# First graph layer: four windows of a chunk summed in one PSUM bank and added to the node sums at once

## The chip, the cores and the metric

The program runs on one core of a Trainium2 chip. The metric is the device time of one execution in microseconds (us), lower is better. A profile of one execution shows what each engine did: PE (TensorE, matmuls), PEld (its weight loads), DVE (VectorE), ACT (ScalarE), POOL (GpSimd, which here issues the gathers) and SP (SyncE, which issues the plain transfers). A letter q behind an engine's name stands for its sequencer: the part that reads the engine's instructions, waits on semaphores, loads registers and hands work to the engine.

## The reference

A graph of 100,000 nodes with 32 features and 50,000 edges, sorted by their target node `dst`. The part that matters here is the first of two blocks, three layers that each replace a node's features by the mean over its incoming edges:

```python
cnt = segment_sum(ones, dst, num_segments=N)
denom = maximum(cnt, 1.0)[:, None]
scale = 1.0 / (num_layers + 1)
final = x * scale
for _ in range(num_layers):                       # 3 layers
    summed = segment_sum(x[src], dst, num_segments=N)
    x = summed / denom
    final = final + x * scale
```

Behind it stand a layer norm of `x + final`, an edge network over `src` and `dst` with its two segment sums, a node network and a second layer norm.

## The kernel before

The 50,000 edges, padded to 50,176, are cut into 98 chunks (`NCH`) of 512 edges; a chunk is 4 tiles (`U`) of 128 edges, one edge to a partition. Nodes are counted in blocks of 128; `node_sums[p, b, :]` holds the sums of node 128 b + p, 32 floats each (`D`). As the edges are sorted by target, the 128 edges of a tile point into a window of 4 blocks (`WB`) that begins at the tile's base block, `base_row[tile]`, known only on the chip.

The function `front()` holds four steps that matter. First DVE, ACT and PE prepare indices and a short list of the edges whose source has itself incoming edges (up to 332 us of the profile). Then come the three layers, as one loop over n = 0 to 3·98-1, with k the layer (0, 1, 2) and c the chunk. Layer k = 0 works on all 4 tiles of a chunk; layers 1 and 2 work on 2 tiles of the short list (`CW`), with windows of 8 blocks (`WC`), for sources without incoming edges have a mean of zero.

For each chunk of layer 0:

- POOL issues 4 gathers (L436), each fetching 128 rows of `x` into a tile of a ring of 65 chunks. It begins these gathers at the very start of the program and needs a free place of the ring, nothing else.
- ACT makes three of the four one-hot matrices `lanes` (which of the 128 lanes the target is) by three squares (L1066) and one rectifier (L1071), waiting before the latter until PE is done with the chunk before the last (`summed`). Every second chunk it also clears a group of 16 blocks of `node_sums` (L1089).
- DVE runs `products(n)`: the fourth one-hot matrix (L735), then `spread` (L737), the gathered rows times the weight 1/degree, placed into the 4 block columns of the window: 128 x 512. Then `adds(n-1)`: it loads the four bases of the chunk before into registers (L748) and adds four times 128 columns of the PSUM bank to `node_sums` at the register's place (L755), each addition waiting for the one before, since windows overlap.
- PE waits for lanes, spread and the additions of the chunk before the last (its bank, of two), and issues four float32 matmuls of 128 columns, one per tile (L899); each stands in the trace as two weight loads and two matmuls.
- SP stores finished groups of 16 blocks as `means[0]` (L978), with a store of zeros beside each (L980), and copies gathered rows to `rows0` (L937).

Before the first gather of layer 1 POOL waits until all groups of `means[0]` are stored (L454 is its gather line there). The order on each engine is the order in which the code issues; nothing reorders it. The loop on DVE is

```python
for n in range(3 * NCH):
    k, c = divmod(n, NCH)
    products(n)
    ...
    if c:
        adds(n - 1)
    if c == NCH - 1:
        adds(n)
```

`added_by` turns (layer, chunks) into the count of additions that the semaphore `added` has then seen; PE, DVE and SP wait by it. `flag` chooses at run time between the short way (`edges_fast`) and a general one; `bads` collects the conditions that rule the short way out.

Of the kernel before, what the change touches and what calls it, by code (L numbers as in the profile page):

```python
# [14 lines left out]
P = 128  # L15
U = 4
# [72 lines left out]
def gnn(nc, x, src, dst, edge_attr, W1f, b1f, W2f, b2f, W1b, b1b, W2b, b2b, W1n, b1n, W2n, b2n, out):  # L89
# [19 lines left out]

    CW = 2  # L110
# [49 lines left out]
    with ExitStack() as ctx:  # L160
        scope = [ctx]

        def sb(name, shape, dt=F32):
            return ctx.enter_context(nc.sbuf_tensor(name, shape, dt))
# [30 lines left out]
        node_sums = sb("node_sums", [P, NBLK + WC, D])  # L195
# [36 lines left out]
        def front():  # L232


            with ExitStack() as lctx:
# [9 lines left out]
                def carve(shape, dt=F32, size=4):  # L245

                    n = shape[1] * (shape[2] if len(shape) == 3 else 1)
                    words = -(-n * size // 32) * 8
                    t = scratch[:, taken[0]:taken[0] + words]
                    taken[0] += words  # L250
                    assert taken[0] <= (NBLK + WC - SCRATCH) * D
                    t = (t if dt == F32 else t.bitcast(dt))[0:shape[0], 0:n]
                    return t.rearrange("p (a b) -> p a b", a=shape[1]) if len(shape) == 3 else t
# [20 lines left out]
                top, bads, bad = carve([P, 3]), carve([P, 3]), carve([P, 1])  # L274
# [30 lines left out]
                base_c_row = tmp("base_c_row", [1, CTILES], I32)  # L305
                lane_no, one = tmp("lane_no", [P, P]), tmp("one", [P, 1])
# [54 lines left out]
                def group_of(g):  # L361
                    return node_sums[:, g * GB:min((g + 1) * GB, NBLK + WC), :]

                def tiles_of(k):
                    return CW if k else U

# [7 lines left out]
                def added_by(k, chunks):  # L374

                    return sum(tiles_of(j) * NCH for j in range(k)) + tiles_of(k) * chunks
# [17 lines left out]
                with nc.Block() as block:  # L394
# [65 lines left out]
                    def _(dve):  # L460
# [140 lines left out]
                        for m in range(WB):  # L601
# [33 lines left out]
                                             in1=bases[:, :, 0:1].broadcast_to([P, NCH, U]), op=ALU.subtract))  # L635
                        step(v.tensor_tensor(out=vals[:, :, 4], in0=rel_chunk, in1=window, op=ALU.add))
# [80 lines left out]
                        step(v.tensor_reduce(top[:, 2:3], win_c, AX, ALU.max))  # L717
                        for i, over_it in enumerate((WIN, CW * P + 1, WC)):
                            ins = v.tensor_scalar(bads[:, i:i + 1], top[:, i:i + 1], float(over_it), None, ALU.is_ge)
# [22 lines left out]
                        def adds(n):  # L742

                            k, c = divmod(n, NCH)
                            t, w, row = (CW, WC, base_c_row) if k else (U, WB, base_row)
                            if k == 0:
                                dve.wait_ge(emptied_sums, last_group_of(c) + 1)
                            bases = nc.values_load_multi_w_load_instructions(  # L748
                                row[0:1, c * t:(c + 1) * t], engines=[nc.vector.engine], min_val=0, max_val=NBLK,
# [73 lines left out]
                    def _(pe):  # L823
# [50 lines left out]
                        for c in range(NCH):  # L874
# [3 lines left out]
                            for j in range(CW):  # L878
                                b, t = divmod(c * CW + j, PACK)
                                for u in range(j, U):  # L880
# [10 lines left out]
                                         ).then_inc(counted, 1)  # L891
                        for n in range(3 * NCH):
                            h, k = n % 2, n // NCH
                            t, w = (CW, WC * D) if k else (U, WB * D)
                            pe.wait_ge(lanes_ready, n + 1)
                            pe.wait_ge(spread_ready, n + 1)
                            hold(pe, added, added_by(*divmod(n - 1, NCH)) if n > 1 else 0)
                            for u in range(t):
                                ins = nc.tensor.matmul(bank[h][:, u * w:(u + 1) * w], lanes[h][:, u, :],  # L899
                                                       spread[h][:, u * w:(u + 1) * w], start=True, stop=True)  # L900
                            ins.then_inc(summed, 1)
# [97 lines left out]
                    def _(act):  # L999
# [102 lines left out]
                        nc.scalar.copy(group_of(NG), zeros[:, 0:WC * D].rearrange("p (b d) -> p b d", d=D)  # L1102
# [1288 lines left out]
```

## Time and profile before

| | |
|---|---|
| time, 3 runs | 2512.86 us median, 2511.29 to 2516.83 |
| the profiled execution | 2511.44 us, span 2509.5 us |
| preparation | 0 to 332 us |
| layer 0 | 332 to 564 us |
| layers 1 and 2 | 564 to 1155 us |
| edge and node networks | 1155 to 2509 us |
| busy share: DVE, POOL, PE, ACT | 81%, 70%, 69%, 50% |

The profile page gives busy time by engine, the span in 40 slices and groups of instructions; the trace behind it can be asked for a timeline, for the waits of an engine, for the instructions of a line, and for sums over stretches. Busy is not the same as bounding: an engine that is busy all through a stage can still have another one set the stage's end.

### The profile page before, as it was taken

The page shows a single profiled execution, that of the slowest core. Times are in us where ns is not written, and L with a number is a line of the kernel's source. Part 1 is how long each engine was busy: PE and PEld are TensorE (multiplying, and loading weights), DVE is VectorE, ACT ScalarE, POOL GpSimd, SP SyncE. Part 2 cuts the span into 40 slices and gives each one's busy share as a digit, 9 for nine tenths or more (in the row PEclk, how much of TensorE's full clock was granted, in tenths as well). Part 3 has the DMA queues.
Part 4 walks back from the last instruction along what each step waited for, and adds up shares of the span by engine and source line. Part 5 has one row for each costly group of instructions (what it writes and reads, how often), then busy time and mean ns, then how long its engine had stood idle before and what let it go on. Part 6 is the DMA issues. An engine that isn't in the chain of part 4 may idle for free. (4 is left out here: it accounts for less than half of the span.)

```text
span 2509.5 us, 61769 instructions
## 1 busy us (share of the span) xinstructions
PE 1740.3 (69%) x18457; PEld 1197.1 (48%) x18457; DVE 2035.4 (81%) x6275; ACT 1254.9 (50%) x3021; POOL 1750.5 (70%) x1492
## 2 busy tenths in 40 slices
PE   0334556675676566664888788798788788748886
PEld 0223345563443333332555555555555555536664
DVE  2998988875666688887898888888888888838887
ACT  0769667773444455554444444444444444326664
POOL 6877777757777676551788888888888888853331
PEclk9999987766656655555898988987988988879998
DMA  2035224447888432333555555555555555447775
GB/s 53 10 93 145 46 81 137 145 132 171 206 213 209 124 96 87 94 95 105 97 101 95 94 94 94 94 94 94 94 94 94 94 94 94 71 114 196 196 189 129
DMA packets 553042, 286.08 MB, mean 114 GB/s; under 512 B 354304, under 2 KB 470888, under 8 KB 552912
## 3 DMA queue, kind: packets, MB, share of 16 engines
q1 hardware_dynamic: 351484, 236.05, 33.7%
q0 software_dynamic: 87808, 22.57, 12.8%
q10 hardware_dynamic: 113620, 26.05, 5.4%
q8 instruction: 43, 0.70, 0.1%
q14 instruction: 87, 0.71, 0.1%
HBM read 180.98 MB, written 103.48 MB: 113 GB/s over the span
## 5 line engine op out<-in xcount | busy, mean ns | idle before, releaser
L1735 POOL DMA_INDIRECT backward<-h_sums,h_put_src x392 | 639.1, 1630 | 138.1 <-issue 84.4
L899 PE MATMUL bank<-spread,lanes 128*128 128x128 f32 (+1 forms) x1568 | 538.8, 502 | 281.8 <-DVE spread L737 197.7
L899 PEld LDWEIGHTS bank<-spread,lanes 128*128 128x128 f32 x1568 | 359.5, 289 | 460.5 <-ACT lanes L1071 280.6
L436 POOL DMA_INDIRECT ring<-in_x_dram,src_get x308 | 323.9, 1052 | 93.9 <-issue 91.7
L755 DVE TENSOR_TENSOR node_sums<-node_sums,bank 128x128 f32 (+1 forms) x784 | 276.1, 352 | 109.8 <-PE bank L899 29.9
L1725 POOL DMA_INDIRECT h_y_src<-y_rows,get_c x196 | 208.5, 1064 | 101.7 <-issue 101.7
L1071 ACT ACTIVATE lanes<-off,one 128x256 f32<-128x256 f32 (+1 forms) x294 | 159.7, 543 | 216.8 <-PE bank L899 211.8
L454 POOL DMA_INDIRECT late<-means,get_c x196 | 192.8, 984 | 106.5 <-issue 49.8
L454 POOL DMA_INDIRECT ring<-means,get_c x196 | 200.3, 1022 | 82.9 <-issue 59.5
L1997 PE MATMUL bank<-h_unpack,h_s_part 128*32 128x512 bf16 x588 | 200.1, 494 | 0.0
L2004 PE MATMUL bank<-h_feat_t,w1e 128*128 128x512 f32 x196 | 120.5, 699 | 66.0 <-ACT h_feat_t L2075 65.3
L1610 PE MATMUL bank<-h_hi,h_hot 128*128 128x32 bf16 x1568 | 131.0, 179 | 46.3 <-DVE node_sums L1618 45.8
L1948 PEld LDWEIGHTS bank<-h_y_hi,h_pick 128*128 128x128 bf16 x1568 | 120.3, 97 | 80.6 <-issue 80.6
L1601 DVE TENSOR_SCALAR h_hot<-steps,hot_at 128x512 bf16<-128x512 f16 x392 | 154.4, 395 | 0.0
L1948 PE MATMUL bank<-h_y_hi,h_pick 128*128 128x32 bf16 x1568 | 130.1, 179 | 26.4 <-DVE h_y_lo L1834 26.4
L2174 POOL COPY s_fb<-node_sums 128x512 f32 (+1 forms) x49 | 34.7, 708 | 162.1 <-PE bank L2201 153.5
L1610 PEld LDWEIGHTS bank<-h_hi,h_hot 128*128 128x128 bf16 x1568 | 121.5, 97 | 52.9 <-DVE node_sums L1618 50.2
L1962 PE MATMUL bank<-w2e,h_hid 128*128 128x64 f32 x784 | 128.8, 316 | 25.6 <-ACT h_hid L2085 20.9
L1962 PEld LDWEIGHTS bank<-w2e,h_hid 128*128 128x128 f32 x784 | 113.6, 223 | 53.3 <-ACT h_hid L2085 52.5
L1066 ACT ACTIVATE off<-lane_no,lane_c_at 128x128 f32<-128x128 f32 x392 | 135.0, 391 | 3.4
L1824 DVE TENSOR_SCALAR h_pick<-h_at,h_node_of 128x512 bf16<-128x512 f16 x392 | 131.3, 394 | 1.5 <-DMA h_at<-place_dram 1.5
L1610 PE MATMUL bank<-h_mid,h_hot 128*128 128x32 bf16 x1568 | 130.1, 179 | 0.2 <-issue 0.2
(308 smaller groups left out, 5214.8 us busy)
## 6 DMA issues: line engine op xcount, KB each, us to landing
means<-node_sums SPq DMA_DIRECT2D x98, 256.0 KB, 2.3
backward<-zeros SPq DMA_DIRECT2D x98, 256.0 KB
h_y_win<-y_lanes SPq DMA_DIRECT2D x392, 64.0 KB
h_rows<-src_padded SPq DMA_DIRECT2D x98, 256.0 KB
x_in<-means SPq DMA_DIRECT2D x49, 256.0 KB, 3.0
y_rows<-y_out SPq DMA_DIRECT2D x49, 256.0 KB, 2.3
y_lanes<-y_out SPq DMA_DIRECT2D x49, 256.0 KB, 2.7
h_at<-place_dram SPq DMA_DIRECT2D x98, 128.0 KB
```

The costliest lines, as they stand in the source:

```text
L436: pool.indirect_dma_start(ring[n % RING][:, u, :], None, x, bass.IndirectOffsetOnAxis((get[SRC][:, n, u:u + 1] if n >= FIRST else first_id ...
L454: pool.indirect_dma_start(row[:, j, :], None, means[k - 1], bass.IndirectOffsetOnAxis(get_c[:, CW * c + j:CW * c + j + 1].bitcast(U32), 0) ...
L755: v.tensor_tensor(out=o, in0=o, in1=bank[n % 2][:, u * w * D:(u + 1) * w * D].rearrange("p (m d) -> p m d", m=w), op=ALU.add).then_inc(add ...
L899: ins = nc.tensor.matmul(bank[h][:, u * w:(u + 1) * w], lanes[h][:, u, :], spread[h][:, u * w:(u + 1) * w], start=True, stop=True)
L1071: nc.scalar.activation(lanes[h][:, 0:t, :], off[:, 0:t, :], ACT.Relu, bias=one[:, 0:1], scale=-1.0).then_inc(lanes_ready, 1)
L1601: return nc.vector.tensor_scalar(hot[:, u, :], steps[:, :], hot_at[:, bass.ds(c, 1), u:u + 1].squeeze(1), None, ALU.is_equal)
L1610: ins = nc.tensor.matmul(banks[u // 2][:, at:at + w], hot[:, u, m * P:(m + 1) * P], part[:, u, 0:w], start=(i == 0), stop=(i == len(parts) ...
L1725: pool.indirect_dma_start(y_src[n % AHEAD][:, j, :], None, means[2], bass.IndirectOffsetOnAxis(get_c[:, CW * n + j:CW * n + j + 1].bitcast ...
L1735: pool.indirect_dma_start(backward[u // 2], bass.IndirectOffsetOnAxis(ix_put[m % 2][:, u:u + 1].bitcast(U32), 0), sums[m % 2][:, u, 0:D], ...
L1948: ins = nc.tensor.matmul(y_bank[:, u * D:(u + 1) * D], pick[h][:, m, u * P:(u + 1) * P], part[:, u, m, :], start=(m == i == 0), stop=(m == ...
L1962: ins = nc.tensor.matmul(o, hid[h][:, u * P:(u + 1) * P], w2e[:, :], start=False, stop=(u == U - 1))
L1997: ins = nc.tensor.matmul(bank[h][3 * D:, :], part[:, a, :], unpack[h][:, a, :], start=(a == i == 0), stop=(a == CW - 1 and i == 2))
```

## The change

For layer 0 only. PE loads four registers per chunk from a new row `far_row`: the distance in blocks of each tile's base from the base of the chunk's first tile, held between 0 and 9. It opens the bank with one bf16 matmul of zeros over 416 columns (13 blocks = 9 + 4, `REST`), and then accumulates the four float32 matmuls into it, each at its register's column offset. DVE loads one base per chunk in place of four, and makes one addition of 416 columns in place of four of 128. The preparation gains one row operation, one maximum over 392 columns and one comparison (the distance must not exceed 9, else the flag sends the program the general way). `node_sums` grows by five blocks, and the two clearings of its last part go from 256 to 416 columns. Layers 1 and 2 compute as before, with counts shifted.

```diff
+    FAR = 9
+    REST = FAR + WB
...
-        node_sums = sb("node_sums", [P, NBLK + WC, D])
+        node_sums = sb("node_sums", [P, NBLK + max(WC, REST), D])
...
                 def added_by(k, chunks):

-                    return sum(tiles_of(j) * NCH for j in range(k)) + tiles_of(k) * chunks
+                    return chunks + NCH * ((k > 0) + CW * (k > 1)) if k < 1 else NCH + CW * ((k - 1) * NCH + chunks)
...
+                        v.tensor_scalar(far_row[:, :], rel_chunk[0:1, :], 0.0, float(FAR), ALU.max, ALU.min)
+                        v.tensor_reduce(top[:, 3:4], rel_chunk, AX, ALU.max)
...
+                        v.tensor_scalar(bads[:, 3:4], top[:, 3:4], float(FAR), None, ALU.is_gt)
...
-                            t, w, row = (CW, WC, base_c_row) if k else (U, WB, base_row)
+                            t, w, row = (CW, WC, base_c_row) if k else (1, REST, base_row)
+                            at = c * t if k else c * U
...
-                                row[0:1, c * t:(c + 1) * t], engines=[nc.vector.engine], min_val=0, max_val=NBLK,
+                                row[0:1, at:at + t], engines=[nc.vector.engine], min_val=0, max_val=NBLK,
...
+                        no_lanes, no_rows = (zeros[:, 0:m // 2].bitcast(BF16) for m in (P, REST * D))
                         for n in range(3 * NCH):
-                            h, k = n % 2, n // NCH
+                            h, (k, c) = n % 2, divmod(n, NCH)
                             t, w = (CW, WC * D) if k else (U, WB * D)
                             pe.wait_ge(lanes_ready, n + 1)
                             pe.wait_ge(spread_ready, n + 1)
                             hold(pe, added, added_by(*divmod(n - 1, NCH)) if n > 1 else 0)
+                            if k == 0:
+                                far = nc.values_load_multi_w_load_instructions(
+                                    far_row[0:1, c * U:(c + 1) * U], engines=[nc.tensor.engine], min_val=0, max_val=FAR,
+                                    skip_runtime_bounds_check_because="the row is bounded to it")[1]
+                                nc.tensor.matmul(bank[h][:, 0:REST * D], no_lanes, no_rows, start=True, stop=False)
                             for u in range(t):
-                                ins = nc.tensor.matmul(bank[h][:, u * w:(u + 1) * w], lanes[h][:, u, :],
-                                                       spread[h][:, u * w:(u + 1) * w], start=True, stop=True)
+                                ins = nc.tensor.matmul(bank[h][:, u * w:(u + 1) * w] if k else bank[h][:, bass.ds(far[u] * D, w)],
+                                                       lanes[h][:, u, :], spread[h][:, u * w:(u + 1) * w], start=(k > 0),
+                                                       stop=(k > 0 or u == U - 1))
                             ins.then_inc(summed, 1)
```

## Rows read from the trace of the kernel before

**Rows 1.** Busy time by stretch: us, busy us (count) per engine, granted clock, DMA

```profile
core 0: us, PE busy (x) PEld busy (x) DVE busy (x) ACT busy (x) POOL busy (x), PEclk, DMA share, GB/s
332.00:564.00 232.00, 160.94 (x788) 140.18 (x788) 184.56 (x589) 180.54 (x450) 163.39 (x164) 0.73 0.44 132
564.00:838.00 274.00, 178.79 (x392) 105.46 (x392) 173.91 (x341) 117.72 (x294) 200.29 (x196) 0.62 0.82 202
```

**Rows 2.** Timeline of DVE, two chunks of layer 0: start, us, instruction, count

```profile
449.94 0.28 DVE L735 TENSOR_SCALAR lanes<-steps,lane_at 128x128 f32<-128x128 f16 x1
450.14 0.69 DVE L737 TENSOR_TENSOR spread<-y_out,into 128x512 f32<-128x512 f32 x1
450.74 1.57 DVE L755 TENSOR_TENSOR node_sums<-node_sums,bank 128x128 f32 x4
452.23 0.28 DVE L735 TENSOR_SCALAR lanes<-steps,lane_at 128x128 f32<-128x128 f16 x1
```

**Rows 3.** Timeline of DVE, end of layer 0 and start of layer 1

```profile
559.89 0.68 DVE L737 TENSOR_TENSOR spread<-ring,into 128x512 f32<-128x512 f32 x1
560.49 1.58 DVE L755 TENSOR_TENSOR node_sums<-node_sums,bank 128x128 f32 x4
562.45 1.57 DVE L755 TENSOR_TENSOR node_sums<-node_sums,bank 128x128 f32 x4 [0.39 <-DVE node_sums L755]
572.58 0.69 DVE L737 TENSOR_TENSOR spread<-ring,into_c 128x512 f32<-128x512 f32 x1 [8.55 <-DMA ring<-means,get_c]
```

**Rows 4.** Timeline of POOL, last gather of layer 0, first two of layer 1

```profile
544.12 0.94 POOL L436 DMA_INDIRECT ring<-in_x_dram,src_get  x1 [0.30 <-issue]
568.44 0.94 POOL L454 DMA_INDIRECT ring<-means,get_c  x1 [23.38 <-DMA means<-node_sums]
569.69 0.95 POOL L454 DMA_INDIRECT ring<-means,get_c  x1 [0.30 <-issue]
```

**Rows 5.** Timeline of SP, its last stores of layer 0

```profile
564.06 0.33 SPq L978 DMA_DIRECT2D means<-node_sums  x1
...
565.44 0.41 SPq L978 DMA_DIRECT2D means<-node_sums  x1
```

**Rows 6.** Waits of POOL, 332 to 564 us: us in total, times, longest

```profile
POOL ring L436 <- issue: 38.1, 125, 0.3
POOL z L436 <- issue: 4.9, 16, 0.3
POOL sq L436 <- issue: 4.6, 15, 0.3
POOL ring L436 <- DVE spread L737: 2.1, 7, 0.3
```

**Rows 7.** Groups by shape, 345 to 640 us: busy us, mean ns, idle before

```profile
L755 DVE TENSOR_TENSOR node_sums<-node_sums,bank 128x128 f32 x379 | 108.2, 285 | 42.1 <-DVE node_sums L755 1.8
...
L755 DVE TENSOR_TENSOR node_sums<-node_sums,bank 128x256 f32 x48 | 20.2, 420 | 6.0 <-issue 1.0 <-PE bank L899 0.7
```

**Rows 8.** Timeline of PE, a chunk at 2.4 GHz and one at 1.2 GHz

```profile
455.49 1.13 PE L899 MATMUL bank<-spread,lanes 128*128 128x128 f32 x8 [0.54 <-issue]
...
464.73 2.04 PE L899 MATMUL bank<-spread,lanes 128*128 128x128 f32 x8 [1.26 <-DVE spread L737]
```

**Rows 9.** Timeline of PE, six bf16 matmuls of 512 columns, 1300 us

```profile
1300.73 1.47 PE L1997 MATMUL bank<-h_unpack,h_s_part 128*32 128x512 bf16 x6
```

**Rows 10.** Lines 748, 2352 and 28: ns min/median/max, first and last start us

```profile
L748 DVEq TENSOR_LOAD <-base_c_row x196: 523/604/1406, 575.1 to 1153.6; - x196
L748 DVEq TENSOR_LOAD <-base_row x98: 337/343/592, 333.6 to 561.8; - x98
...
L2352 DVEq TENSOR_LOAD <-flag x1: 315/315/315, 1168.7 to 1168.7; - x1
L2352 PEldq TENSOR_LOAD <-flag x1: 485/485/485, 1168.8 to 1168.8; - x1
...
L28 PEldq FUSED_REGOPS  x101: 37/42/51, 1217.6 to 2478.5; - x101
```

**Rows 11.** PE's sequencer at 452.3 us, and its matmuls in 452.42 to 452.5

```profile
L26 PEldq EVENT_SEMAPHORE  x1: 804/804/804, 452.3 to 452.3; - x1
...
L899 PE MATMUL bank<-spread,lanes x2: 421/421/421, 452.2 to 452.4; 128*128 128x128 f32 x2
```

**Rows 12.** Timeline of ACT, two chunks of layer 0

```profile
453.44 0.60 ACT L1089 COPY node_sums<-zeros 128x512 f32<-128x512 f32 x1
453.95 0.98 ACT L1066 ACTIVATE off<-lane_no,lane_at 128x128 f32<-128x128 f32 x3
455.06 0.61 ACT L1071 ACTIVATE lanes<-off,one 128x384 f32<-128x384 f32 x1
455.70 0.99 ACT L1066 ACTIVATE off<-lane_no,lane_at 128x128 f32<-128x128 f32 x3
456.72 0.61 ACT L1071 ACTIVATE lanes<-off,one 128x384 f32<-128x384 f32 x1
457.24 0.60 ACT L1089 COPY node_sums<-zeros 128x512 f32<-128x512 f32 x1
```

**Rows 13.** Timeline of DVE in the preparation

```profile
322.34 0.32 DVE L696 TENSOR_SCALAR node_sums<-node_sums 1x196 f32<-1x196 f32 x1
...
330.60 0.56 DVE L716 TENSOR_REDUCE node_sums<-hot_at 128x1 f32<-128x392 f32 x1
331.08 0.35 DVE L717 TENSOR_REDUCE node_sums<-node_sums 128x1 f32<-128x196 f32 x1
331.46 0.28 DVE L719 TENSOR_SCALAR node_sums<-node_sums 128x1 f32<-128x1 f32 x3
...
332.33 0.26 DVE L735 TENSOR_SCALAR lanes<-steps,lane_at 128x128 f32<-128x128 f16 x1
```

More of the change, by code:

```diff
@@ L250, in carve @@
                     taken[0] += words
-                    assert taken[0] <= (NBLK + WC - SCRATCH) * D
+                    assert taken[0] <= (NBLK + max(WC, REST) - SCRATCH) * D
                     t = (t if dt == F32 else t.bitcast(dt))[0:shape[0], 0:n]
@@ L273, in front @@
                 order_bad, order_any = carve([NCH, 3]), carve([NCH, 1])
-                top, bads, bad = carve([P, 3]), carve([P, 3]), carve([P, 1])
+                top, bads, bad = carve([P, 4]), carve([P, 4]), carve([P, 1])
                 ones_col, trash_i = carve([P, 1]), carve([P, 1, 1], I32)
@@ L305, in front @@
                 base_c_row = tmp("base_c_row", [1, CTILES], I32)
+                far_row = tmp("far_row", [1, TILES], I32)
                 lane_no, one = tmp("lane_no", [P, P]), tmp("one", [P, 1])
@@ L361, in group_of @@
                 def group_of(g):
-                    return node_sums[:, g * GB:min((g + 1) * GB, NBLK + WC), :]
+                    return node_sums[:, g * GB:min((g + 1) * GB, NBLK + max(WC, REST)), :]
                 def tiles_of(k):
@@ L1101, in _ @@
                             root(g)
-                        nc.scalar.copy(group_of(NG), zeros[:, 0:WC * D].rearrange("p (b d) -> p b d", d=D)
+                        nc.scalar.copy(group_of(NG), zeros[:, 0:max(WC, REST) * D].rearrange("p (b d) -> p b d", d=D)
                                        ).then_inc(cleared, 1)
```

## The prediction

> **What bounds the kernel now.** I read the busy time by stretch first: layer 0 takes 232 us, from 332 to 564 [rows 1]. PE is granted 0.73 of its full clock there, so it spends some 46% of the time at 2.4 GHz and 54% at 1.2 GHz. Then DVE's timeline: a chunk repeats every 2.29 us (449.94 to 452.23), and in it stand lanes (0.20 us to the next start), spread (0.60) and the four additions (1.49), back to back with no idle time [rows 2]. 98 chunks of 2.29 us are 224 us; with about 4 us at the start and 4 at the end that is the stage. So DVE sets the pace of layer 0.
>
> But it doesn't alone set what its end is worth. POOL's timeline shows the last gather of layer 0 issued at 544.12, then 23.4 us of nothing, until the stores of `means` have landed and layer 1 can gather, at 568.44 [rows 4]. POOL spends layer 0 issuing at its own pace: between gathers it waits 0.3 us for itself, and hardly for DVE [rows 6]; 164 gathers in the stretch up to 545 us [rows 1], one each 1.3 us, so 5.2 us per chunk, more than twice DVE's 2.29. 392 less those 164, 228 gathers or 57 chunks, lie ready when DVE starts, and it uses this stock up. Whatever becomes faster on DVE, chunk 97 can't begin before its rows have landed. A gather of layer 1 that started at 569.69 let its spread begin at 572.58 [rows 3, 4], 2.89 us later; the last gather of layer 0 thus lands at about 547.0. DVE now ends at 562.45 + 1.57 = 564.02 [rows 3]. Only the 17 us between these two can be won, less what one chunk takes from landing to sum. It is the first thing to see here: the stage's busy sums promise much more.
>
> **The change part by part.**
>
> *DVE's additions.* An addition of 128 columns takes 285 ns and one of 256 takes 420 [rows 7], so 1.05 ns a column; 416 columns come to 420 + 160 x 1.05 = 588 ns. The trace has none of 416. Bounds: 0.42 (a row of 256) and 0.69 (spread's 512 columns [rows 2]); I take 0.59. As instructions overlap by some 0.08 us (0.28 against 0.20 from start to start), a chunk on DVE becomes 0.20 + 0.60 + 0.51 = 1.31 us, against 2.29. The base load of one register in place of four costs 315 to 604 ns in the sequencer [rows 10], beside the lanes and spread work that runs meanwhile (0.80 us); if that cover were gone, it would be 0.3 to 0.6 us a chunk, and DVE still stood at 1.9.
>
> *ACT.* Unchanged: from one clearing to the next, two chunks, 453.44 to 457.24 = 3.80 us, 0.1 of it waiting [rows 12]. So 1.85 us a chunk is a floor that DVE's new 1.31 goes under: ACT is next in line.
>
> *PE.* Each chunk gains one register load, one opening matmul and register arithmetic for four offsets. The opening is 416 columns of bf16; six matmuls of 512 such columns take 1.47 us, of which the last one's tail is some 0.17, so 0.216 each at 2.4 GHz [rows 9], which makes 0.18 for 416 and twice that, 0.35, at 1.2 GHz. The float32 matmuls keep their 1.13 us at 2.4 GHz and 2.04 at 1.2 [rows 8]. So a chunk's work on PE, d, is about 1.35 or 2.40 us. The load comes behind PE's waits in program order, thus after spread is ready, and holds back everything of the chunk. Its nearest row is PE's own load of the flag, 485 ns [rows 10]; on DVE a load of four from `base_row` took 343 ns (28 more than its single one), and one from `base_c_row` 604. Bounds: 0.34 and 0.75 (0.485 plus the 0.26 between DVE's two kinds). I take 0.49. Register arithmetic on PE is 37 to 51 ns each [rows 10]; I put 0.1 us ahead of the first matmul, and the rest beside running matmuls.
>
> *A rule that speaks against it.* The load measured 343 ns on DVE and 485 on PE [rows 10]. The Trainium skill (DMA: Bandwidth & Descriptors, Latency and other measured facts) gives `tensor_load` a floor of about 600 ns, to be spread over several uses. By it PE's part would be 0.11 us longer each chunk, and the loop below 0.06, which leaves the gathers in front and moves the end by 0.1; the rows on `base_row` and `flag` go under that floor, the 604 on `base_c_row` doesn't.
>
> *The loop through PE and DVE.* There are two banks, so chunk n+1 starts on PE only after: the end of chunk n-1 on PE, its addition (0.16 to see it, then 0.51), lanes (0.20), spread (0.69), the semaphore (0.04), load and arithmetic (0.59), and then d. That is 2.19 + d for two chunks: (2.19 + 1.35)/2 = 1.77 us a chunk at 2.4 GHz, (2.19 + 2.40)/2 = 2.30 at 1.2. With the load at 0.75 it is 1.90 and 2.43. At the clock share of now (54% at 1.2 GHz) and ACT's floor of 1.85: 0.46 x 1.85 + 0.54 x 2.30 = 2.09 us.
>
> *Where that is cut off.* DVE starts at 332.33 [rows 13]. To be through 97 chunks when the last rows land at 547.0 a chunk may take (547.0 - 333)/98 = 2.18 us; less 1 us for the preparation, 2.17. A pace of 2.09 is inside; the loop then waits for gathers over the last chunks. End: landing 547.0; lanes and spread 0.89, so 547.9; semaphore, load and arithmetic 0.63; PE 2.40 (it idles between these last chunks, so I take 1.2 GHz): 550.9; addition 0.16 + 0.59: 551.7. Now it is 564.02. **Gain 12.3 us**; with PE at 2.4 GHz 13.4.
>
> *What follows it.* From the last addition to the last store's issue 1.4 us and to POOL's first gather of layer 1 4.4 us (564.02, 565.44, 568.44) [rows 3 to 5]. SP has the same stores in the same order, and its groups are due each second chunk, so both numbers stay: POOL begins at 556.1. From there the code is the old one and everything shifts.
>
> *Preparation.* On DVE a maximum over 392 columns, 0.56 us (L716 is that shape), a row operation on one partition of 392, about 0.45 (0.32 for 196), and a comparison of one column, 0.1 [rows 13]: 1.1 us at most, less where DVE would have waited for PE. It delays layer 0's start, not the gathers, so it costs nothing while the gathers set the end, and 1.1 us if they don't. The longer clearings (416 for 256 columns) are 0.16 us on ACT, twice, with nobody waiting. Layers 1 and 2 keep their instructions.
>
> **Sum.** 2511.44 - 12.3 = 2499.1 us for an execution like the profiled one. That one lies 1.4 us below the median of the three runs, so the median becomes 2512.86 - 12.3 = 2500.6.
>
> **The rivals.** (a) *The clock stays low and the loop sets the end.* All at 1.2 GHz: 2.30 a chunk, 98 x 0.01 + 1.1 = 2 us slower than now, so 2515; with the load at 0.75 us and the clock share of now, 0.46 x 1.90 + 0.54 x 2.43 = 2.19, the end comes 98 x 0.10 - 1.1 = 8.7 us earlier, 2504. For it: 54% at 1.2 GHz now. Against it: all cases with a share like now's keep at least two thirds of the gain. (b) *The other side: the load doesn't overlap PE's own work.* If PE's sequencer can read the registers only once the matmuls before have ended, PE becomes serial: d + 0.65, which is 2.00 us at 2.4 GHz and 3.05 at 1.2, 2.57 at now's share. Then the stage takes 98 x 0.28 + 1.1 = 28 us more: 2541. It decides from 2.28 us a chunk on, that is from 27% of the time at 1.2 GHz on. Against it: one row of PE's sequencer. It saw the addition counter reach its value at 452.3, when the last addition ended, while two of the eight matmuls ahead of that wait still ran, the last starting at 452.4 [rows 2, 11]: it had passed at least one matmul that hadn't started. No row shows that for a load on PE, nor what a matmul with a register in its address costs. (c) *The change doesn't do what it says*: a distance over 9 would send the program the general way, far slower. Tiles start about 2 blocks apart, so the fourth lies near 6; worked out from the inputs the largest is 7. I give it nothing.
>
> **How the numbers follow.** Gathers set the end, gain 11 to 14 us: 0.64, forecast 2500.6, own range 2498 to 2503. A part of it, 5 to 11 us: 0.08. Within 5 us of now (0.2%, about what a measurement of this kernel tells from no change): 0.12. Slower, mostly (b) with a clock better than now's: 0.16, from 2518 to 2541. Faster is 0.72. The range for 8 in 10 runs from 2495 (a landing 2 us sooner, PE at 2.4 GHz, and a low run) to 2518, which takes in (a) whole and leaves (b) out.
>
> **What would show it.** L755 in layer 0: 98 additions near 0.59 us in place of 392. DVE idle in 332 to 547 us, and in the last chunks waiting for gathers of `x`. POOL's last gather of layer 0 still near 544 and its first of layer 1 near 556, the idle time before it down from 23.4 to about 11. A TENSOR_LOAD on PE's sequencer, 98 times, near 0.49 us. Layers 1 and 2 as long as now. The prediction is wrong if a chunk on PE takes over 2.17 us in the middle of the stage, if POOL's own gathers move, or if the layers behind give the 12 us back.

## The result, and the profile after

| | us | runs |
|---|---|---|
| before, median (lowest to highest) | 2515.62 (2511.29 to 2518.05) | 6 |
| changed, median (lowest to highest) | 2496.94 (2490.50 to 2503.23) | 6 |
| ratio | 0.9927, 95% interval 0.9905 to 0.9948 | |

The kernel is faster by 18.7 us between the medians. A second comparison, in a later session, gave less: 2500.33 against 2513.00, ratio 0.9943 (0.9929 to 0.9957), 12.7 us. The middle of the two is 15.7 us. The predicted 12.3 us (a ratio of 0.9951) lies just outside the first interval and inside the second; the forecast median of 2500.6 us was missed by 3.7 us in the first comparison and by 0.3 in the second. 2496.94 us is inside the range of 2495 to 2518 and just under the author's own narrower one of 2498 to 2503. The last stage of the kernel, behind the last scatter, hides a part of it in the profiled pair: it took 295.9 us before and 304.0 after (span less that scatter's start), while in the nine profiles of the experiments below it lay between 293.0 and 303.5 with no change in its code. So the gain is read at marks ahead of it, not at the span.

The windows of the changed kernel, to be held against [rows 1]. The columns are the same: the stretch in us, busy us (and count) of PE, PE's weight load, DVE, ACT and POOL, the granted clock, DMA share, GB/s.

```profile
core 0 of [0], span 2500.8 us
333.00:498.00 165.00, 114.60 (x787) 94.55 (x787) 120.65 (x264) 160.26 (x399) 125.69 (x130) 1.00 0.50 154
498.00:548.00 50.00, 21.64 (x99) 18.36 (x99) 14.63 (x32) 20.20 (x52) 32.15 (x34) 0.57 0.35 105
552.00:822.00 270.00, 166.74 (x392) 100.08 (x392) 172.13 (x340) 117.68 (x294) 198.36 (x196) 0.67 0.85 201
```

Layer 0 now has two parts. Up to 498 us ACT is busy for 160 of 165 us and PE is granted its full clock, 2.4 GHz, where the old kernel had 0.73. After that every engine but POOL, which goes on issuing gathers at its own pace, is idle much of the time, and PE, which waits between chunks for rows, is granted 0.57. Layer 1, from 552, takes the 270 us that it took before.

The costs of the new instructions, first the group of the addition over 333 to 552 us (busy us, mean ns, idle before):

```profile
L762 DVE TENSOR_TENSOR node_sums<-node_sums,bank 128x416 f32 x98 | 57.5, 587 | 47.3 <-PE bank L912 44.7 <-issue 1.8
```

Then, by source line, PE's register load, its opening matmul, its register arithmetic, and DVE's load (ns least/median/most, first and last start):

```profile
L907 PEldq TENSOR_LOAD <-far_row x98: 327/334/657, 336.2 to 544.3; - x98
...
L910 PE MATMUL bank<-zeros x98: 336/336/554, 336.7 to 544.7; 128*128 128x416 bf16 x98
...
L912 PEldq FUSED_REGOPS  x392: 46/46/46, 336.8 to 545.1; - x196
...
L755 DVEq TENSOR_LOAD <-base_row x98: 302/308/658, 334.6 to 543.9; - x98
```

The timeline of DVE, two chunks in the middle of layer 0, then the end of layer 0 and its first spread of layer 1 (start, us, instruction, count, idle before it and what ended that), to be held against [rows 2, 3].

```profile
399.65 0.59 DVE L762 TENSOR_TENSOR node_sums<-node_sums,bank 128x416 f32 x1 [0.90 <-PE bank L912]
400.16 0.28 DVE L741 TENSOR_SCALAR lanes<-steps,lane_at 128x128 f32<-128x128 f16 x1
400.37 0.68 DVE L743 TENSOR_TENSOR spread<-ring,into 128x512 f32<-128x512 f32 x1
401.05 0.59 DVE L762 TENSOR_TENSOR node_sums<-node_sums,bank 128x416 f32 x1
...
403.38 0.59 DVE L762 TENSOR_TENSOR node_sums<-node_sums,bank 128x416 f32 x1 [0.94 <-PE bank L912]
...
543.29 0.29 DVE L741 TENSOR_SCALAR lanes<-steps,lane_at 128x128 f32<-128x128 f16 x1 [5.29 <-DMA ring<-in_x_dram,src_get]
543.50 0.68 DVE L743 TENSOR_TENSOR spread<-ring,into 128x512 f32<-128x512 f32 x1
544.10 0.58 DVE L762 TENSOR_TENSOR node_sums<-node_sums,bank 128x416 f32 x1
547.02 0.59 DVE L762 TENSOR_TENSOR node_sums<-node_sums,bank 128x416 f32 x1 [2.35 <-PE bank L912]
556.18 0.69 DVE L743 TENSOR_TENSOR spread<-ring,into_c 128x512 f32<-128x512 f32 x1 [8.56 <-DMA ring<-means,get_c]
```

DVE, which had no idle time, now waits in the middle for PE and at the end for rows. The two waits, in 333 to 552 us, and who holds PE in 345 to 498 us (us in total, times, longest):

```profile
DVE node_sums L762 <- PE bank L912: 44.7, 51, 4.1
DVE lanes L741 <- DMA ring<-in_x_dram,src_get: 31.7, 9, 5.3
...
PE bank L910 <- ACT lanes L1085: 38.8, 41, 1.1
```

PE in turn waits for ACT's lanes, and ACT for nobody: the pace is ACT's. Last, POOL's end of layer 0, against [rows 4]:

```profile
539.27 0.95 POOL L439 DMA_INDIRECT ring<-in_x_dram,src_get  x1 [0.30 <-issue]
552.07 0.94 POOL L457 DMA_INDIRECT ring<-means,get_c  x1 [11.86 <-DMA means<-node_sums]
553.32 0.94 POOL L457 DMA_INDIRECT ring<-means,get_c  x1 [0.30 <-issue]
```

The idle time ahead of layer 1 has shrunk from 23.38 to 11.86 us, as forecast. And the last gather itself begins 4.85 us sooner (544.12 to 539.27), which was not: that POOL's own gathers move was one of the prediction's signs of being wrong. Together they bring layer 1 forward by 16.4 us (568.44 to 552.07). In the second profile of the same kernel the last gather is at 541.03 and layer 1 at 553.83, 14.6 us sooner. The last scatter, some 1645 us later, starts 16.8 us sooner (2213.57 to 2196.75): what layer 0 gained is kept by all that follows up to there.

### The profile page after: what moved, and what is told of

Same layout as the page of the kernel before. It is cut to its first block and busy times, and to the rows that moved or that the text cites. A ratio compares the mean times of both kernels' runs of the same rounds, so it can differ in the third digit from the quotient of the medians.

```text
span 2500.8 us, 61870 instructions
## 1 busy us (share of the span) xinstructions
PE 1711.9 (68%) x18555; PEld 1166.9 (47%) x18555; DVE 1989.1 (80%) x5984; ACT 1254.8 (50%) x3021; POOL 1740.8 (70%) x1492
## 5 line engine op out<-in xcount | busy, mean ns | idle before, releaser
L912 PE MATMUL bank<-spread,lanes 128*128 128x128 f32 (+1 forms) x1568 | 484.8, 459 | 223.4 <-DVE spread L743 170.9
L912 PEld LDWEIGHTS bank<-spread,lanes 128*128 128x128 f32 x1568 | 318.1, 254 | 382.8 <-ACT lanes L1085 221.6
L762 DVE TENSOR_TENSOR node_sums<-node_sums,bank 128x256 f32 (+1 forms) x490 | 221.8, 453 | 111.0 <-PE bank L912 72.1
```

The costliest lines, as they stand in the source:

```text
L762: v.tensor_tensor(out=o, in0=o, in1=bank[n % 2][:, u * w * D:(u + 1) * w * D].rearrange("p (m d) -> p m d", m=w), op=ALU.add).then_inc(add ...
L912: ins = nc.tensor.matmul(bank[h][:, u * w:(u + 1) * w] if k else bank[h][:, bass.ds(far[u] * D, w)], lanes[h][:, u, :], spread[h][:, u * w ...
```

## The experiments

The theory: DVE's long additions set the pace of layer 0; once they are gone, POOL's last gather of layer 0 sets its end. Rivals: PE's new work, not DVE's, decides; or DVE is still what decides, and a faster DVE would bring more. To these comes the question that the result itself raised: why the last gather moved. The edits are shown in short: `...` stands for what is left out, and so are counts of a semaphore that change with them.

| label | last gather of layer 0 | first gather of layer 1 | median us | ratio (95%) |
|---|---|---|---|---|
| before, as profiled | 544.12 | 568.44 | | |
| after_again | 541.03 | 553.83 | 2500.33 | 0.9943 (0.9929 to 0.9957) |
| pe_alone | 543.16 | 569.73 | 2514.04 | 1.0013 (0.9999 to 1.0027) |
| adds_alone | 541.83 | 554.35 | 2500.08 | 0.9941 (0.9922 to 0.9960) |
| dve_slack | 544.21 | 557.32 | 2503.07 | 0.9968 (0.9949 to 0.9988) |
| before_lane | 524.36 | 571.27 | 2517.01 | 0.9998 (0.9984 to 1.0012) |
| after_lane | 519.21 | 531.99 | 2476.79 | 0.9840 (0.9820 to 0.9860) |
| after_into | 534.87 | 547.61 | 2493.48 | 0.9913 (0.9888 to 0.9937) |
| all_psum | 515.53 | 527.07 | 2465.25 | 0.9794 (0.9776 to 0.9811) |
| pe_whole | 541.99 | 581.79 | 2529.47 | 1.0048 (1.0032 to 1.0065) |

Each ratio is against runs of the kernel before in the same session; its medians were 2513.00 for the first four, 2516.57 for the next four and 2518.39 for the last.

### The changed kernel again: after_again

The kernel itself, unedited.

> The changed kernel once more, in five rounds. The pair of profiles so far gives layer 0 ending 16.4 us earlier (last addition 547.6 against 564.0), but only 8.7 us less span: the node stage after the last scatter took 304.0 us against 295.9. If that stage varies by itself from run to run, the rounds give 2512 to 2518 before and 2493 to 2502 after, a ratio of 0.992 to 0.995. If the change itself lengthens it, the new profile shows 304 us again and the ratio stays near 0.996.

2500.33 us. The marks repeat within 2 us, and the 2 us are the last gather's. The last stage took 302.0 us here and 301.9 in before_lane, which has the old layer 0: it varies by itself, and the change doesn't lengthen it.

### PE's additions to the program, without the long addition: pe_alone

```diff
-    opening matmul: start=True, stop=False
+    opening matmul: start=True, stop=True
-    nc.tensor.matmul(bank[h][:, bass.ds(far[u] * D, w)], ..., start=(k > 0), stop=(k > 0 or u == U - 1))
+    nc.tensor.matmul(bank[h][:, u * w:(u + 1) * w], ..., start=True, stop=True)
-    t, w, row = (CW, WC, base_c_row) if k else (1, REST, base_row)
+    t, w, row = (CW, WC, base_c_row) if k else (U, WB, base_row)
```

> The change's part on PE alone: the register load and the opening by zeros in each chunk of layer 0, but static columns and the four old additions. Theory (gathers and DVE set layer 0; PE's part is covered): DVE keeps 2.29 us a chunk, the last addition ends at 564 to 566 and the time is within 0.2% of before. Rival (the load isn't covered by the matmuls of the chunk before): a chunk takes 2.4 us or more at 1.2 GHz, the end comes 5 to 25 us later.

It took 2514.04 us, the time of before within its interval; the last addition ended at 565.24 us, 1.2 later than in before. But the run tested less than it was meant to: with `far` used by nothing, the register load fell out of the program. In its place the line left only this:

```profile
L907 PEldq EVENT_SEMAPHORE  x98: 51/51/51, 333.8 to 561.7; - x98
```

So it shows that the opening matmul and the preparation cost about 1 us beside the old additions, which the times don't tell from nothing, and says nothing of the load. The run pe_whole, last below, makes up for that.

### DVE's addition alone: adds_alone

PE keeps its old four windows and has no load and no opening; DVE adds 416 columns once. The placement of the windows is left out.

```diff
-    far = nc.values_load_multi_w_load_instructions(far_row[...], ...)[1]
-    nc.tensor.matmul(bank[h][:, 0:REST * D], no_lanes, no_rows, start=True, stop=False)
-    nc.tensor.matmul(bank[h][:, bass.ds(far[u] * D, w)], ..., start=(k > 0), stop=(k > 0 or u == U - 1))
+    nc.tensor.matmul(bank[h][:, u * w:(u + 1) * w], ..., start=True, stop=True)
```

> The change's part on DVE alone: one addition of 416 columns per chunk in layer 0, while PE issues its four static matmuls as before, with no load and no opening. It leaves out placing the four windows at their offsets, so the sums of layer 0 are wrong. Theory (the gathers set the end): the last gather of x still goes out at 539 to 544 us and the last addition ends 8 us behind it, so the time equals that of the whole change within 2 us; PE's part costs nothing. Rival (PE's part costs something on the path): 3 us or more faster than the whole change.

2500.08 us, which is the whole change's 2500.33. From the last gather to layer 1 it took 12.52 us, against 12.80 in after_again. So PE's load, opening and register arithmetic cost some 0.3 us behind the last gather and otherwise nothing beside the short addition: no rival in which PE's new work decides is left for this kernel.

### Half a microsecond more for DVE in each chunk: dve_slack

```diff
     op=ALU.add).then_inc(added, 1)
+    if k == 0:
+        v.tensor_reduce(extra[:, c:c + 1], steps[:, :], AX, ALU.max)
```

> The whole change, and on DVE one reduction of 512 columns more per chunk of layer 0, 0.5 to 0.6 us, that nothing needs. Theory (the gathers set the end, a chunk may take up to 2.17 us): the pace in the stretch with gathers in stock goes from 1.85 to about 2.0 us a chunk, chunk 88 starts 10 to 15 us later, and the last addition still ends within 1.5 us of the whole change's; time equal. Rival (DVE's own busy time counts to the end): 0.15 us x 98 = 15 us slower, nearly the whole gain gone.

DVE's timeline shows the added instruction, and what it makes of a chunk:

```profile
430.83 0.58 DVE L763 TENSOR_TENSOR node_sums<-node_sums,bank 128x416 f32 x1
431.32 0.68 DVE L766 TENSOR_REDUCE extra<-steps 128x1 f32<-128x512 f16 x1
431.92 0.32 DVE L742 TENSOR_SCALAR lanes<-steps,lane_at 128x128 f32<-128x128 f16 x1
...
432.82 0.59 DVE L763 TENSOR_TENSOR node_sums<-node_sums,bank 128x416 f32 x1
```

Over the first 88 chunks (331.8 to 507.8 us) one took 2.00 us in place of 1.87, and DVE waited for PE only 1.7 us in 345 to 508 us. 98 chunks of 0.6 us are 59 us of work, and 2.7 us of it shows: 2503.07 against 2500.33, with ratios whose intervals overlap. Layer 1 starts 3.5 us later than in after_again, and 3.2 of it is the last gather going out later (544.21 for 541.03). Layer 1 follows the last gather at the same distance, 13.1 us here and 12.8 in after and after_again; in the kernel before it was 24.3. A DVE that decides is excluded.

The last addition ended at 552.85 us, though, 3.5 us behind after_again's 549.36, where at most 1.5 was expected. DVE's pace reaches the end by way of the gathers. The main group of them over 332 to 548 us in this run (count, busy us, mean ns):

```profile
L440 POOL DMA_INDIRECT ring<-in_x_dram,src_get x132 | 132.4, 1003 | 40.2 <-issue 38.7 <-DVE spread L744 1.5
```

In after_again the same 132 were busy for 129.0 us. At the new pace 38 gathers began 0.4 us into a `spread` and took 1.08 to 1.15 us each in place of 0.94; the section on after_into shows why. By the start of layer 2 the delay is gone (824.65 against 824.48 us).

### A gather of 18.8 us, and what frees it: before_lane and after_lane

Both kernels have one gather long before layer 0 that lasts 18.78 us. The timeline of POOL in the changed kernel:

```profile
78.48 1.01 POOL L439 DMA_INDIRECT ring<-in_x_dram,src_get  x1 [0.30 <-issue]
79.80 18.78 POOL L439 DMA_INDIRECT ring<-in_x_dram,src_get  x1 [0.30 <-issue]
```

DVE's comparisons, by source line, which begin with it:

```profile
L597 DVE TENSOR_TENSOR node_sums<-lane_no,node_sums x74: 680/691/726, 79.6 to 127.2; 128x512 bf16<-128x512 f32 x74
```

The comparisons have both operands in SBUF and run back to back until 99.6 us; from then on they come in threes with gaps of 0.17 us between, and the gathers beside them take 0.94 to 1.17 us. The edit, the same in both kernels, puts one of the two in PSUM:

```diff
+    step(v.tensor_copy(bank[1][:, 0:TILES], flat(lane)))
-    in1=lane[:, c, :].unsqueeze(2).broadcast_to([P, U, P]), op=ALU.is_equal
+    in1=bank[1][:, c * U:(c + 1) * U].unsqueeze(2).broadcast_to([P, U, P]), op=ALU.is_equal
```

In the kernel before:

> The kernel before, with one operand of the one-hot matrices of the preparation (the 128x512 comparison of DVE, 98 less 24 chunks) read from PSUM in place of SBUF. In both traces one gather of x hangs for 18.78 us, from 79.4 to 98.2, just while DVE runs these comparisons back to back with both inputs in SBUF. Theory (two SBUF inputs on DVE hold up the gather, and in the kernel before DVE sets layer 0): the 18.78 us gather is gone, the last gather of x goes out at about 525 in place of 544, and the time doesn't change (within 0.2%). Rival (the gathers set the end in the kernel before, too): 18 us faster. Second rival (the hang has another cause): the 18.78 us stay.

In the changed one:

> The same edit in the changed kernel. Theory (the gathers set the end of layer 0 after the change): the 18.78 us gather is gone, the last gather of x goes out at 521 in place of 539, the last addition ends at about 530 in place of 547.6, and the time is 17 us under the changed kernel's, about 2480. DVE's and ACT's pace of 1.85 us a chunk would end at 515 and isn't in the way. Rival (another engine sets the end): no change, or less than 5 us.

POOL in after_lane, at the same place and at the end of layer 0:

```profile
79.66 0.94 POOL L439 DMA_INDIRECT ring<-in_x_dram,src_get  x1 [0.30 <-issue]
...
519.21 0.94 POOL L439 DMA_INDIRECT ring<-in_x_dram,src_get  x1 [0.31 <-issue]
531.99 0.94 POOL L457 DMA_INDIRECT ring<-means,get_c  x1 [11.84 <-DMA means<-node_sums]
```

The long gather is gone, and the last one goes out 20 us sooner in either kernel. The kernel before makes nothing of it (0.9998): its DVE sets the end, and POOL only waits longer, 45.96 us. The changed kernel makes all of it: 2476.79, ratio 0.9840 where after_again had 0.9943, 26 us by the ratios and 23.5 by the medians. By the marks it is less, 21.8 us at layer 1 and 20.5 at the last scatter (2197.07 to 2176.61), and 17 was forecast: besides the long gather those behind it became shorter, too (0.94 us each). This is the clearest evidence that the gathers, which bounded nothing before, bound the end of layer 0 after the change.

### The same contention inside layer 0: after_into

From 332 us on, most gathers take 944 ns, and some over 1.2 us: in the kernel before 20 of 164 and in the changed one 7. In the kernel before, 16 began 0.17 us into a `spread` product, which multiplies two operands in SBUF, and all 16 took 1.33 us. First POOL, then DVE:

```profile
402.15 1.33 POOL L436 DMA_INDIRECT ring<-in_x_dram,src_get  x1 [0.30 <-issue]
403.78 0.94 POOL L436 DMA_INDIRECT ring<-in_x_dram,src_get  x1 [0.30 <-issue]
```

```profile
401.98 0.69 DVE L737 TENSOR_TENSOR spread<-ring,into 128x512 f32<-128x512 f32 x1
```

The Trainium skill (SBUF — State Buffer, Who interferes with whom) says that a DVE instruction with two inputs from SBUF contends with a GpSimd instruction that reads SBUF, and that one with a single such input, outside its two-port modes, doesn't. The edit moves the weights `into` of layer 0 to PSUM:

```diff
+    weights_to_psum(into)
-    in1=weights[:, c * t:(c + 1) * t, :].unsqueeze(3).broadcast_to([P, t, w, D]),
+    in1=weights.unsqueeze(3).broadcast_to([P, t, w, D]),   # layer 0: from banks 4 to 7
```

> The changed kernel with the weights of layer 0's spread read from PSUM (copied there once, before layer 0), so that the spread has one SBUF input in place of two. In the kernel before, 20 of 164 gathers in layer 0 took over 1.2 us in place of 0.94, and all 16 that began 0.2 us into a spread took 1.33. Theory (the spread holds them up): no gather of layer 0 over 1.2 us, the last gather 3 to 4 us earlier than in the changed kernel, time 3 us less. The copies cost 2 us at the start of layer 0, which the gathers cover. Rival (the phase is a coincidence): the 7 long gathers of the changed kernel stay.

The gathers of layer 0 over 332 to 548 us by group, of before, of after and of after_into in this order (count, busy us, mean ns):

```profile
L436 POOL DMA_INDIRECT ring<-in_x_dram,src_get x132 | 131.3, 995 | 40.2 <-issue 38.1 <-DVE spread L737 2.1
```

```profile
L439 POOL DMA_INDIRECT ring<-in_x_dram,src_get x132 | 127.6, 966 | 40.2 <-issue 37.5 <-DVE spread L743 2.4 <-DMA rows<-ring 0.3
```

```profile
L439 POOL DMA_INDIRECT ring<-in_x_dram,src_get x132 | 124.8, 945 | 40.2 <-issue 38.4 <-DVE spread L756 1.8
```

With one operand in PSUM the gathers are all of one length: the longest of these 132 took 999 ns, where after has one of 1472. The rival of a coincidence is out, for 53 gathers of layer 0 began inside a `spread` here, and none of them took over 0.96 us. The last gather goes out at 534.87 and the time is 2493.48, ratio 0.9913 against 0.9943 for after_again, with intervals that just overlap, so the gain of its own is only likely. The rule of the page holds here.

What a gather loses depends on where in the spread it begins. In the nine profiles whose spreads read both operands from SBUF, gathers that began 0.05 us into one took about 1.46 us, at 0.17 us 1.33, at 0.4 us 1.09, and from 0.6 us on 0.94. Nearly all that had begun before the spread took 0.94 as well; a few that had begun 0.11 to 0.15 us before it took 1.6.

This settles why the last gather moved. The waits between the gathers are the same in before and after (40.2 us), so the time is in the gathers. With the two smaller groups (`z` and `sq`, 16 gathers each) the busy time fell from 163.5 to 158.9 us, 4.6 of the 4.85. The larger part of it is a matter of phase. About as many gathers began inside a spread, 25 in before and 26 in after, but with the old pace of 2.29 us most fell 0.17 us into it, and with the new one 18 of the 26 fell 0.4 us or more into it, where less is lost. Of the time over 0.944 us a gather, 6.8 us in before and 4.0 in after lie up to 498 us. Behind it, where the new DVE waits for rows, lie 2.0 and 0.2. The change thus brought 1.8 us by idling there, and the other 2.8 by luck: adds_alone, with the same work on DVE, had its last gather at 541.83.

### Both, and layer 1 too: all_psum

The two edits above, and the weights of layers 1 and 2 in PSUM as well:

```diff
+    if n == NCH:
+        weights_to_psum(into_c)
-    weights = into_c[:, c * t:(c + 1) * t, :] if k else psum_weights(c, w)
+    weights = psum_weights(c, w)
```

> All of it in the changed kernel: comparisons of the preparation, and the weights of the spreads in all three layers, read from PSUM. Theory: as the two runs with one edit each, 17 and 3 us, but now the pace of 1.85 us a chunk (ACT's) and 2 us of copies bring the end of layer 0 to about 525; and in layer 1, where 196 gathers take 259 us for 196 x 1.25 = 245, up to 10 us more. Together 25 to 30 us under the changed kernel, about 2470. If layer 1 is set by its stores and loads of 256 KB instead, only 20.

```profile
core 0 of [0], span 2461.1 us
527.00:785.00 258.00, 166.99 (x392) 101.90 (x392) 171.07 (x340) 117.72 (x294) 186.88 (x196) 0.67 0.89 210
```

2465.25 us (2462.81 to 2466.22): 51 us under the kernel before and 35 under the changed one (its 2500.33 us is from another session), more than the 25 to 30 expected, as after_lane had been. Layer 1 now lasts 258 us in place of 270, and POOL is busy for 187 us in it, where it was 200 [rows 1]. That POOL sets layer 1's pace is argued from this, not tried by itself.

### PE's part whole, with the load kept: pe_whole

PE does all that it does in the changed kernel; DVE keeps four additions, which read the bank at a distance of 96 columns, so that they stay inside the 416. Their sums are not those of the four tiles.

```diff
-    t, w, row = (CW, WC, base_c_row) if k else (1, REST, base_row)
+    t, w, row = (CW, WC, base_c_row) if k else (U, WB, base_row)
-    in1=bank[n % 2][:, u * w * D:(u + 1) * w * D]
+    in1=bank[n % 2][:, u * 96:u * 96 + w * D]      # layer 0
```

> The change's whole part on PE (register load, opening by zeros, four matmuls at register columns) with DVE's four old additions of 128 columns. In the run of PE's part with static columns nothing used the registers, and the load had dropped out of the program; here it is in. It leaves out that the additions take the windows from where PE puts them (each takes 128 of the 416 columns), so the sums of layer 0 are wrong. Theory (PE's part fits beside DVE's 2.29 us a chunk): pace 2.29, last addition at 564 to 566, time within 0.2% of before. Rival (the load waits for PE to run dry, PE serial): at the clock share of the kernel before 2.4 us a chunk or more, the end 10 us later or more.

2529.47 us, 1.0048 (1.0032 to 1.0065): slower by 11 us. That it would fit beside a DVE chunk of 2.29 us has fallen. The rival's number came, the last addition ending 13.3 us later (577.32 for 564.03), but not its mechanism: 16 of the 98 loads ran while matmuls of the chunk before did, so the load doesn't wait for PE to run dry.

Its spreads by source line over 333 to 545 us (ns least/median/most, first and last start), then the window of the same stretch, then the waits of ACT, PE and DVE in 345 to 545 us:

```profile
L743 DVE TENSOR_TENSOR spread<-ring,into x70: 672/683/723, 333.8 to 543.6; 128x512 f32<-128x512 f32 x70
```

```profile
333.00:545.00 212.00, 131.84 (x769) 111.58 (x769) 160.70 (x512) 158.58 (x395) 160.43 (x163) 0.88 0.42 126
```

```profile
ACT lanes L1085 <- PE bank L912: 49.2, 78, 1.7
PE bank L910 <- DVE node_sums L762: 40.1, 30, 1.6
...
PE bank L910 <- ACT lanes L1085: 25.3, 29, 1.3
DVE node_sums L762 <- PE bank L912: 8.3, 13, 1.0
```

These 70 spreads and 16 more that read other buffers are 86 in 209.8 us, 2.47 us a chunk. The loop of the prediction, with the long additions (0.16 + 1.49 in place of 0.16 + 0.51) and the load as it measured here (0.47 us on the mean of 98, and 0.1, in place of 0.59), is 0.16 + 1.49 + 0.20 + 0.69 + 0.04 + 0.57 = 3.15 us plus d, for two chunks: 2.25 at 2.4 GHz, below DVE's 2.29, but 2.78 at 1.2 GHz. The clock was granted 0.88, some 24% of the time low, so the loop adds 0.24 x (2.78 - 2.29) = 0.12 us a chunk. That is an estimate. The kernel before took 2.34 us a chunk on the mean of its first 88 (its spreads began at 332.52 and 538.79), not 2.29, which is the median; so 0.13 us a chunk are to be explained. The trace agrees with the loop: DVE, which in the kernel before never waits for PE in 345 to 545 us, does so 13 times here, for 8.3 us, and of the 97 chunks 15 took 2.8 to 3.3 us, each with at least 2.0 us of it at 1.2 GHz, while the median is 2.29 still.

The parts therefore don't add up. PE's part alone costs 11 us, DVE's part alone brings 13, and both together bring 13: by the terms of the loop, the short addition takes 0.98 us out (1.49 to 0.51) and PE's part puts up to 0.92 in (0.57 for load and arithmetic, 0.35 for the opening at 1.2 GHz).

## Why the prediction was right, and where it was off

**What bounds layer 0, and what its end is worth: right.** The pace of DVE could have given up to 98 x (2.29 - 1.85) = 43 us at ACT's pace; only what lay above the last gather came. before_lane and after_lane show both halves.

**DVE's additions: right.** 587 ns for 416 columns, 588 forecast. Its load took 308 ns and stayed hidden.

**ACT is next in line: right.** A chunk took (498.26 - 333.54)/88 = 1.87 us up to 498, against the floor of 1.85; ACT was busy for 160 of 165 us.

**The mixed pace of 2.09: wrong term.** It took over the old share of the clock, 54% of the time at 1.2 GHz. The granted clock was 1.00 up to 498 us and 0.57 behind it. The windows of 345 to 498 us, of before and of after:

```profile
345.00:498.00 153.00, 106.37 (x535) 92.78 (x534) 124.15 (x398) 120.19 (x300) 117.04 (x119) 0.74 0.46 141
```

```profile
345.00:498.00 153.00, 106.85 (x745) 87.74 (x744) 114.22 (x250) 148.98 (x371) 116.44 (x121) 1.00 0.53 165
```

In the same busy time PE did 745 matmuls in place of 535, at the full clock. Either part of the change raises the clock by itself: with the openings at the old pace (pe_alone) 0.92 was granted in this stretch, with the new pace and no opening (adds_alone) 1.00. The low clock was in the part where the gathers decide, so the error moved nothing. Rival (a), the loop at 1.2 GHz, didn't come up.

**The load on PE: two sizes, not one.** 334 ns at the median, under the lower bound of 0.34, but 447 ns on the mean, near the 0.49 forecast: 57 of the 98 loads took 0.33 to 0.47 us, the other 41 0.52 to 0.66. The short ones are near the load of four on DVE, 343. The Trainium skill's floor of about 600 ns (DMA: Bandwidth & Descriptors, Latency and other measured facts) isn't borne out by those 57; the 41 come near it. Of the 41, 39 ran while DVE loaded its base, which suggests two loads at once. But two other runs speak against that. PE's loads in dve_slack, then in pe_whole:

```profile
L910 PEldq TENSOR_LOAD <-far_row x98: 327/331/783, 334.4 to 549.5; - x98
...
L907 PEldq TENSOR_LOAD <-far_row x98: 327/341/634, 336.4 to 573.7; - x98
```

In dve_slack 80 of the 98 ran beside a load of DVE, and 5 in all took over 0.5 us; in pe_whole none did, and 48 took over 0.5 us. In pe_whole 47 of these 48 ran while SP issued a transfer and none of the 50 short ones did. What makes a load long stays open.

**Rival (b), the load waits for the matmuls: it didn't come true, as the prediction had thought likelier.** PE's timeline:

```profile
424.54 1.15 PE L912 MATMUL bank<-spread,lanes 128*128 128x128 f32 x8
425.59 0.34 PE L910 MATMUL bank<-zeros 128*128 128x416 bf16 x1
```

The load of the second chunk, and the eight matmuls of the first, by source line:

```profile
L907 PEldq TENSOR_LOAD <-far_row x1: 328/328/328, 425.2 to 425.2; - x1
...
L912 PE MATMUL bank<-spread,lanes x8: 275/275/372, 424.5 to 425.4; 128*128 128x128 f32 x8
```

The load runs from 425.2 to 425.5, matmuls of the old chunk still start at 425.4, and the opening follows the last at 425.59. The opening took 0.17 us to the next start (399.63 to 399.80 in the timeline), 0.18 forecast.

**Where it is cut off: the term that was mis-sized.** The last gather was put at 544.12, as before. It went out at 539.27 and 541.03, 4.85 and 3.09 us sooner, since the gathers lost less to spreads. The prediction named moving gathers as a sign of being wrong, and the sign came. Against this, its rows came later than forecast: from its start to the lanes 4.02 us (543.29), against 2.89 taken from a gather of `means` (2.86 here, 553.32 to 556.18). Why rows of `x` take over a microsecond more wasn't tried. From there to the end of the last addition it was 4.3 us, against 4.7: the load was shorter, and PE was slow, as assumed (the same eight matmuls as at 424.54, here 1.92 us):

```profile
544.96 1.92 PE L912 MATMUL bank<-spread,lanes 128*128 128x128 f32 x8
```

The last addition ended at 547.61, against 551.7 forecast. So 4.85 + 0.4 - 1.1 = 4.1 us more gain than forecast, 16.4 for 12.3; in the second profile 2.3 more. That the forecast time came out so near is in part luck, for the two errors in this term have opposite signs, and the larger one rests mostly on the phase between gathers and spreads.

**What follows: right.** From the last addition to the first gather of layer 1 4.46 us, 4.4 forecast; the layers behind are as long as before (layer 1 269.9 and 270.1 us). The preparation delayed layer 0 by about 1 us (332.52 to 333.54 for the first spread) and cost nothing.

**"It costs nothing while the gathers set the end" hid a condition for PE.** The prediction gave PE's part as free; that is true only with the short addition. pe_whole costs 11 us.

## What to carry to other kernels

Before summing what a faster engine saves, find the last input of the stage and when it arrives: the gain ends there, and the stock that lies ready says how soon. When the new bound is a producer that wasn't one before, its small delays become the kernel's (here an 18.8 us gather far ahead of the layer, worth nothing before and, with the shorter ones behind it, 20 to 24 us after). Two parts of a change that lie in one loop must be priced together, not added.

## What the runs showed of the hardware that was not expected

A DVE instruction with two operands in SBUF holds up GpSimd's gathers. A gather that began within a `spread` took up to 1.48 us in place of 0.94: 1.33 when it began 0.17 us in, 1.09 at 0.4 us, and 0.94 from 0.6 us on. One that began with a row of back-to-back comparisons of about 0.69 us each took 18.78 us. With one operand in PSUM, all 132 gathers of the main group ended within 999 ns and the long one was gone.

Loads of four registers on PE's sequencer took either about 0.33 or about 0.6 us, 57 and 41 of 98, with a median of 334 ns and a mean of 447. One register on DVE took 308 ns at the median, and up to 658. The offsets themselves cost 46 ns of register arithmetic for each matmul call, and no matmul was seen to wait for them.
